# Self-attention of a decoder layer: high and low keys side by side in one product for the first query tile, summed on VectorE

## The chip, the cores and the metric

The kernel runs on one core of a Trainium2 chip. The metric is the device time of one execution in microseconds (us): the median of several executions. TensorE (PE) does matrix products and transposes and has a weight load (PEld) ahead of each product; VectorE (DVE) and ScalarE (ACT) move results out of PSUM and do the elementwise work; GpSimd (POOL) and the DMA queues do the rest. The engines run on their own and meet at semaphores.

## What is computed

A pre-norm decoder layer for 16 sequences of 256 tokens with width 512: self-attention, cross-attention and a mixture of experts, each added to its input. The change lies in self-attention, whose 16 heads share one latent key of 128 columns that is also the value:

```python
k = x @ W_lat + b_lat                                   # (16, 256, 128), one for all heads
q = (x @ W_d + b_d).reshape(Bx, Tx, NH, L)              # 16 heads of 128
q = jnp.transpose(q, (0, 2, 1, 3))
att = jnp.einsum('bhtl,bsl->bhts', q, k) * scale
att = jnp.where(causal[None, None], att, -jnp.inf)
att = jax.nn.softmax(att, axis=-1)
y = jnp.einsum('bhts,bsl->bhtl', att, k)
y = jnp.transpose(y, (0, 2, 1, 3)).reshape(Bx, Tx, NH * L)
return y @ W_proj + b_proj
```

## The kernel before, in words

Every fp32 operand of a product is held as two fp32r parts, a high and a low one. `product` (lines 91 to 95) makes one product of three: high by high (L93), high by low (L94), low by high (L95). Each is a weight load of 128 columns and a matmul. So the left operand's high part is loaded twice, once for L93 and once for L94.

Self-attention is the function `self_attention`. Each engine has its own program, a loop over the 16 sequences (`Fori`), with the heads unrolled inside. The order of work in each engine is written out by hand, and the heads overlap: for h from 1 to 13 TensorE does `query(h + 2)` (the projection of a later head, 12 pairs of weight load and matmul), `probs_t(h)` (three transposes of the probabilities, L538), `scores(h + 1)`, `projected(h - 1)` (six pairs with 512 columns) and `mixed(h)` (probabilities by values, six pairs). Causality is used: the first query tile of 128 rows sees 128 keys, the second 256, so the scores of a head are 128 + 256 = 384 columns (`PK`) of one PSUM bank, `s_ps`, with room for 512.

One head's way through the engines:

- `query`: TensorE fills `q_ps` (shown as a_q_ps or a_x_ps, two buffers in turn), ScalarE writes the high part (L314), VectorE the low part (L397, semaphore `q_lo`).
- `scores` (L525 to L531): TensorE waits for `s_masked` of the head before, then writes `s_ps`, and gives `s_mm`.
- `masked` (L400 to L408) on VectorE: waits for `s_mm` by `hold` (a wait and then an increment of a step semaphore, L85 to L88), then for each query tile one instruction that adds the mask, scales by minus the scale and takes the row minimum: L404 for the first tile (128 columns), L406 for the second (256), which gives `s_masked`. Each is followed by a short read of its accumulator.
- ScalarE takes the exponentials of both tiles with row sums (L320, L322). VectorE's `normalize` takes reciprocals (L413) and scales (L415, L416, semaphore `p_norm`).
- `probs_t`: TensorE waits for `p_norm` and transposes. ScalarE writes the high part (L327), VectorE the low part (L420, `pt_lo`).
- `mixed`: TensorE waits for `pt_lo`, ScalarE and VectorE split the result (L331, L424).

VectorE's order for h from 1 to 13 is `query(h + 2)`, `probs_t(h)`, `masked(h + 1)`, a piece of the next sequence's layer norm for some h, `normalize(h + 1)`, `mixed(h)`. At the end of a sequence the order differs. TensorE puts the transposes of the next sequence's input (L500) ahead of `probs_t(14)`, in the place of a query projection; after `scores(15)`, `projected(13)` and `mixed(14)` come the next sequence's keys (`latent`, L505), which wait for `xt_lo` (L386 on VectorE), and VectorE writes the second half of `xt_lo` after `masked(15)`. Then come `scores(16)` and, after the loop's turn, `scores(1)`: heads 0 and 1 of the next sequence. At that seam VectorE does `mixed(15)`, `masked(16)`, `query(17)`, `normalize(16)`, the two additions of the residual (L474), and after the loop's turn `masked(1)` and `probs_t(0)`; TensorE's `mixed(0)` waits for the last of these.

Of the kernel before, what the change touches and what calls it, by code (L numbers as in the profile page):

```python
# [6 lines left out]
F32 = mybir.dt.float32  # L7
F32R = mybir.dt.float32r
# [3 lines left out]
ALU = mybir.AluOpType  # L12
ACT = mybir.ActivationFunctionType
AX = mybir.AxisListType

P = 128
B, S, D = 16, 256, 512
# [67 lines left out]
def hold(eng, sem, value, step):  # L85

    eng.wait_ge(sem, value)
    eng.sem_inc(step, 1)  # L88


def product(pe, out, lhs, rhs, first, last):

    pe.matmul(out, lhs[0], rhs[0], start=first, stop=False)  # L93
    pe.matmul(out, lhs[0], rhs[1], start=False, stop=False)  # L94
    return pe.matmul(out, lhs[1], rhs[0], start=False, stop=last)  # L95
# [65 lines left out]
def self_attention(nc, x, w_lat, b_lat, w_d, b_d, w_proj, b_proj, causal, ident_in, x1):  # L161

    scale = 1.0 / math.sqrt(L)
    PK = 3 * P
    with ExitStack() as ctx:
        sems = []

        def sb(name, shape, dt=F32):
            return ctx.enter_context(nc.sbuf_tensor("a_" + name, shape, dt))
# [4 lines left out]
        def sem(name):  # L174
            sems.append(ctx.enter_context(nc.semaphore("a_" + name)))
            return sems[-1]

        def parts(name, shape):
            return sb(name + "_hi", shape, F32R), sb(name + "_lo", shape, F32R)
# [8 lines left out]
        bl = sb("bl", [P, 1])  # L188
        bp = sb("bp", [P, D])
        mask = sb("mask", [P, PK])  # L190
# [2 lines left out]
        stats = sb("stats", [P, ST, 8])  # L193
        small = sb("small", [P, 4, ST])
        xt = parts("xt", [P, DC, S])
        kt = parts("kt", [P, S])
        kn = parts("kn", [P, ST, L])
        q = [parts(f"q{n}", [P, S]) for n in range(2)]
        pr = [sb(f"pr{n}", [P, PK]) for n in range(2)]
        top = [sb(f"top{n}", [P, ST]) for n in range(2)]  # L200
        rsum = [sb(f"rsum{n}", [P, ST]) for n in range(2)]
        rinv = [sb(f"rinv{n}", [P, ST]) for n in range(2)]
        pt = parts("pt", [P, PK])
        y = parts("y", [P, S])
        res = sb("res", [P, ST, D])

        s_ps, t_ps, y_ps = (pb(n, [P, 512]) for n in ("s_ps", "t_ps", "y_ps"))
        o_ps = [pb(f"o_ps{n}", [P, D]) for n in range(ST)]
        x_ps = [pb(f"x_ps{n}", [P, 512]) for n in range(2)]
# [6 lines left out]
        ln_chain, xn_ready = sem("ln_chain"), sem("xn_ready")  # L216
        xt_mm, xt_hi, xt_lo = sem("xt_mm"), sem("xt_hi"), sem("xt_lo")
        k_mm, k_hi, k_lo = sem("k_mm"), sem("k_hi"), sem("k_lo")
        kn_mm, kn_ready = sem("kn_mm"), sem("kn_ready")
        res_biased, out_ready = sem("res_biased"), sem("out_ready")  # L220
        sp_step, v_step = sem("sp_step"), sem("v_step")
        q_mm, q_hi, q_lo = sem("q_mm"), sem("q_hi"), sem("q_lo")
        s_mm, s_masked, p_exp, p_inv, p_norm = sem("s_mm"), sem("s_masked"), sem("p_exp"), sem("p_inv"), sem("p_norm")
        t_mm, pt_hi, pt_lo = sem("t_mm"), sem("pt_hi"), sem("pt_lo")
        y_mm, y_hi, y_lo, o_mm = sem("y_mm"), sem("y_hi"), sem("y_lo"), sem("o_mm")

# [56 lines left out]
        @block.scalar  # L283
        def _(act):
            def split(first, last):
                for n in range(first, last):
                    _, hi, _, width = pieces[n]
                    act.wait_ge(raw_in[n % NRAW], 16 * (n // NRAW + 1))
                    act.activation(hi, raw[n % NRAW][:, 0:width], ACT.Copy).then_inc(w_hi, 1)

            act.wait_ge(const_in, 80)
            for s in (q_hi, p_exp, pt_hi, y_hi):
                act.sem_inc(s, SEED)

            def keys(batch):
                for n in range(2):
                    act.wait_ge(xt_mm, batch.done(2, n + 1))
                    act.activation(xt[0][:, 2 * n:2 * n + 2, :].rearrange("p c t -> p (c t)"), x_ps[n][:],
                                   ACT.Copy).then_inc(xt_hi, 1)

            def latent(batch):
                act.wait_ge(k_mm, batch.done(1, 1))
                act.activation(kt[0][:], x_ps[0][:, 0:S], ACT.Identity, bias=bl[:]).then_inc(k_hi, 1)

            def latent_rows(batch):
                act.wait_ge(kn_mm, batch.done(1, 1))
                for n in range(2):
                    last = act.activation(kn[n][:].rearrange("p t l -> p (t l)"), x_ps[0][:, n * S:(n + 1) * S],
                                          ACT.Copy)
                last.then_inc(kn_ready, 1)  # L310

            def query(unit, h, head):
                act.wait_ge(q_mm, unit.done(h))
                act.activation(q[h % 2][0][:], q_ps[h % 2][:, 0:S], ACT.Identity,  # L314
                               bias=bd[:, head:head + 1]).then_inc(q_hi, 1)

            def exps(unit, h):
                act.wait_ge(s_masked, unit.done(h))
                n = h % 2
                act.activation(pr[n][:, 0:P], pr[n][:, 0:P], ACT.Exp, bias=top[n][:, 0:1], scale=-1.0,  # L320
                               accum_out=rsum[n][:, 0:1])
                act.activation(pr[n][:, P:PK], pr[n][:, P:PK], ACT.Exp, bias=top[n][:, 1:2], scale=-1.0,  # L322
                               accum_out=rsum[n][:, 1:2]).then_inc(p_exp, 1)

            def probs_t(unit, h):
                act.wait_ge(t_mm, unit.done(h))
                act.activation(pt[0][:], t_ps[:, 0:PK], ACT.Copy).then_inc(pt_hi, 1)  # L327

            def mixed(unit, h):
                act.wait_ge(y_mm, unit.done(h))  # L330
                act.activation(y[0][:], y_ps[:, 0:S], ACT.Copy).then_inc(y_hi, 1)  # L331

            first, unit = Batch(Values(act), 0), Unit(Values(act))
            split(0, 3)
            keys(first)
            split(3, 1 + DC)
            latent(first)
            query(unit, 0, 0)
            query(unit, 1, 1)
            split(1 + DC, 3 + DC)  # L340
            exps(unit, 0)
            latent_rows(first)
            split(3 + DC, len(pieces))
            with act.Fori(0, B) as i:
                val = Values(act, i)
                unit, nxt = Unit(val), Batch(val, 1)
                probs_t(unit, 0)
                exps(unit, 1)
                query(unit, 2, 2)
                mixed(unit, 0)  # L350
                for h in range(1, H - 2):
                    query(unit, h + 2, h + 2)
                    probs_t(unit, h)
                    exps(unit, h + 1)
                    mixed(unit, h)
                keys(nxt)
                probs_t(unit, H - 2)
                exps(unit, H - 1)
                mixed(unit, H - 2)
                latent(nxt)  # L360
                probs_t(unit, H - 1)
                query(unit, H, 0)
                mixed(unit, H - 1)
                exps(unit, H)
                query(unit, H + 1, 1)
                latent_rows(nxt)

        @block.vector
        def _(v):
# [3 lines left out]
                        split_lo(v, n)  # L373

            v.wait_ge(const_in, 80)
            for s in (q_lo, s_masked, p_inv, p_norm, pt_lo, y_lo, out_ready, ln_chain):
                v.sem_inc(s, SEED)

            def norm(batch):
# [9 lines left out]

            def latent(batch):  # L390
                v.wait_ge(k_hi, batch.done(1, 1))
                v.scalar_tensor_tensor(kt[1][:], x_ps[0][:, 0:S], bl[:], kt[0][:].bitcast(F32), ALU.add,
                                       ALU.subtract).then_inc(k_lo, 1)

            def query(unit, h, head):
# [4 lines left out]
            def masked(unit, h):  # L400
                n = h % 2
                hold(v, s_mm, unit.done(h), v_step)

                v.tensor_tensor_reduce(out=pr[n][:, 0:P], in0=s_ps[:, 0:P], in1=mask[:, 0:P], scale=-scale, scalar=3e38,  # L404
                                       op0=ALU.add, op1=ALU.min, accum_out=top[n][:, 0:1])
                v.tensor_tensor_reduce(out=pr[n][:, P:PK], in0=s_ps[:, P:PK], in1=mask[:, P:PK], scale=-scale,  # L406
                                       scalar=3e38, op0=ALU.add, op1=ALU.min,
                                       accum_out=top[n][:, 1:2]).then_inc(s_masked, 1)  # L408

            def normalize(unit, h):  # L410
                n = h % 2
# [78 lines left out]
        def _(pe):  # L490
# [34 lines left out]
            def scores(unit, h):  # L525
                n = h % 2
                pe.wait_ge(s_masked, unit.done(h - 1))
                pe.wait_ge(q_lo, unit.done(h))
                product(pe, s_ps[:, 0:P], [w[:, 0:P] for w in q[n]], [w[:, 0:P] for w in kt], True, True)
                product(pe, s_ps[:, P:PK], [w[:, P:S] for w in q[n]], [w[:, :] for w in kt], True,  # L530
                        True).then_inc(s_mm, 1)  # L531

            def probs_t(unit, h):
                n = h % 2
# [1580 lines left out]
```

## Time and profile before

| | us |
|---|---|
| median of 3 executions | 3340.86 (3337.12 to 3343.9) |
| the profiled execution | 3328.25 |
| its span, first to last instruction | 3326.4 |
| TensorE matmul busy | 3102.9 (93%) |
| TensorE weight load busy | 2908.0 (87%) |
| VectorE busy | 2132.9 (64%) |
| ScalarE busy | 1585.6 (48%) |

The page of the profile gives busy times, the span in slices with the clock granted to TensorE, and the costliest groups of instructions. The timeline lists instructions in order of time with start, duration, engine, line, operands, and in brackets the idle time of that engine just before and what ended it. Self-attention's 16 sequences lie between about 30 and 1252 us of the span.

### The profile page before, as it was taken

To read this page: it belongs to the slowest core of one execution; us is meant where nothing else is said; L and a number is where in the kernel's file an instruction comes from. 1 tells how busy PE (TensorE), PEld (TensorE's weight loads), DVE (VectorE), ACT (ScalarE), POOL (GpSimd) and SP (SyncE) were. 2 spreads that over 40 slices of the span, in tenths; PEclk is the share of its full clock that TensorE was granted. 3 is DMA by queue.
4 is the path that set the end of the run, shared out by engine and by line. 5 is a ranking of instruction groups with operands and counts; after the bars stand their busy time and mean duration, and the time that the engine had idled before them with its cause. 6 is when DMAs were issued, how large, how long until landed. Compare 5 with 4: busy or idle time off the path is not lost. (4 is left out here: it accounts for less than half of the span.)

```text
span 3326.4 us, 64821 instructions
## 1 busy us (share of the span) xinstructions
PE 3102.9 (93%) x22252; PEld 2908.0 (87%) x22252; DVE 2132.9 (64%) x7109; ACT 1585.6 (48%) x4443; POOL 559.5 (17%) x606
## 2 busy tenths in 40 slices
PE   5999999999999994999999999999999997898498
PEld 5999999999999993999999999999999996786497
DVE  5666666666666664677777777777777775676133
ACT  4544545545454553555454545455555544342254
POOL 1000000000000000222222222222222221003566
PEclk8999999999999997999999999999999998598799
DMA  3000000000000005000000000000000003312466
GB/s 130 20 19 19 19 19 25 32 19 19 19 19 19 19 19 169 1 25 25 25 25 25 25 25 25 7 18 25 25 25 25 25 25 116 125 44 82 149 156 155
DMA packets 86431, 148.77 MB, mean 45 GB/s; under 512 B 9934, under 2 KB 23630, under 8 KB 85888
## 3 DMA queue, kind: packets, MB, share of 16 engines
q1 hardware_dynamic: 76240, 131.46, 11.3%
q0 software_dynamic: 10160, 16.93, 2.4%
q8 instruction: 15, 0.25, 0.0%
q14 instruction: 16, 0.13, 0.0%
HBM read 96.96 MB, written 60.70 MB: 47 GB/s over the span
## 5 line engine op out<-in xcount | busy, mean ns | idle before, releaser
L1112 POOL TENSOR_TENSOR b_qr_lo<-b_tq,b_qr_hi 128x256 fp32r<-128x256 f32 x258 | 190.1, 737 | 1105.7 <-ACT b_qr_hi L880 1105.7
L894 ACT ACTIVATE b_pt_hi<-b_t_ps 128x512 fp32r<-128x512 f32 x256 | 153.3, 599 | 322.0 <-PE b_t_ps L1213 321.1
L996 DVE CUSTOM_DVE_ANT_0 b_pr<-b_s_ps,b_mask 128x256 f32<-128x256 f32 x514 | 197.7, 422 | 157.0 <-PE b_s_ps L95 150.6
L888 ACT ACTIVATE b_pr<-b_pr,b_top 128x256 f32<-128x256 f32 x514 | 257.5, 502 | 7.5 <-DVE b_top L996 6.2
L320 ACT ACTIVATE a_pr<-a_pr,a_top 128x128 f32<-128x128 f32 x257 | 103.4, 402 | 291.2 <-DVE a_top L406 291.2
L486 POOL TENSOR_TENSOR a_res<-a_res,a_bp 128x512 f32<-128x512 f32 x32 | 40.8, 1299 | 1112.2 <-DMA a_res<-in_x 1112.2
L988 DVE TENSOR_TENSOR b_q_lo<-b_qa_ps,b_q_hi 128x256 fp32r<-128x256 f32 x258 | 109.5, 424 | 158.1 <-ACT b_q_hi L882 158.1
L1007 DVE TENSOR_SCALAR b_pr<-b_pr,b_rinv 128x256 f32<-128x256 f32 x514 | 203.7, 438 | 9.1
L898 ACT ACTIVATE b_z_hi<-b_z_ps 128x256 fp32r<-128x256 f32 x256 | 98.6, 385 | 230.3 <-PE b_z_ps L95 228.7
L95 PE MATMUL a_o_ps<-a_wp_hi,a_y_lo 128*128 128x512 f32 x512 | 202.6, 396 | 0.0
L95 PE MATMUL b_o_ps<-b_wvo_hi,b_z_lo 128*128 128x512 f32 x512 | 201.7, 394 | 0.0
L93 PE MATMUL a_o_ps<-a_wp_hi,a_y_hi 128*128 128x512 f32 x512 | 201.6, 394 | 0.0
L94 PE MATMUL a_o_ps<-a_wp_lo,a_y_hi 128*128 128x512 f32 x512 | 201.3, 393 | 0.0
L94 PE MATMUL b_o_ps<-b_wvo_lo,b_z_hi 128*128 128x512 f32 x512 | 200.8, 392 | 0.0
L93 PE MATMUL b_o_ps<-b_wvo_hi,b_z_hi 128*128 128x512 f32 x512 | 200.3, 391 | 0.0
L93 PE MATMUL a_s_ps<-a_kt_hi,a_q_hi 128*128 128x128 f32 (+1 forms) x514 | 164.6, 320 | 14.9 <-DVE a_wp_lo L249 14.9
L1012 DVE TENSOR_TENSOR b_pt_lo<-b_t_ps,b_pt_hi 128x512 fp32r<-128x512 f32 x256 | 174.5, 682 | 0.9
L93 PE MATMUL b_s_ps<-b_kt_hi,b_q_hi 128*128 128x256 f32 x514 | 148.4, 289 | 14.1 <-DVE b_kr_lo L976 7.7
L93 PE MATMUL b_z_ps<-b_pt_hi,b_kn_hi 128*128 128x256 f32 x512 | 146.1, 285 | 11.5 <-DVE b_pt_lo L1012 11.5
L93 PE MATMUL a_q_ps<-a_xt_hi,a_wd_hi 128*128 128x256 f32 x516 | 153.4, 297 | 2.4 <-issue 2.4
L1213 PE MATMUL b_t_ps<-b_ident,b_pr 128*128 128x128 f32 x1024 | 153.7, 273 | 0.2 <-DVE b_pr L1007 0.2
L93 PE MATMUL a_x_ps<-a_xt_hi,a_wd_hi 128*128 128x256 f32 x516 | 151.1, 293 | 0.0
(366 smaller groups left out, 11621.3 us busy)
## 6 DMA issues: line engine op xcount, KB each, us to landing
e_xin<-xg SPq DMA_DIRECT2D x8, 1300.0 KB, 9.9
xg<-s_zeros SPq DMA_DIRECT2D x7, 1300.0 KB, 15.9
a_xin<-in_x SPq DMA_DIRECT2D x17, 512.0 KB, 3.5
b_xin<-x SPq DMA_DIRECT2D x17, 512.0 KB, 3.6
b_ctr<-in_ctx_t SPq DMA_DIRECT2D x17, 512.0 KB, 4.5
a_res<-in_x SPq DMA_DIRECT2D x16, 512.0 KB, 4.3
x<-a_res SPq DMA_DIRECT2D x16, 512.0 KB, 2.7
b_res<-x SPq DMA_DIRECT2D x16, 512.0 KB, 5.5
```

Of the source, the lines that this page charges most:

```text
L93: pe.matmul(out, lhs[0], rhs[0], start=first, stop=False)
L94: pe.matmul(out, lhs[0], rhs[1], start=False, stop=False)
L95: return pe.matmul(out, lhs[1], rhs[0], start=False, stop=last)
L320: act.activation(pr[n][:, 0:P], pr[n][:, 0:P], ACT.Exp, bias=top[n][:, 0:1], scale=-1.0, accum_out=rsum[n][:, 0:1])
L888: last = act.activation(pr[n][:, t, :], pr[n][:, t, :], ACT.Exp, bias=top[n][:, t:t + 1], scale=-1.0, accum_out=rsum[n][:, t:t + 1])
L894: act.activation(pt[0][:].rearrange("p k t -> p (k t)"), t_ps[:], ACT.Copy).then_inc(pt_hi, 1)
L988: v.tensor_tensor(q[h % 2][1][:], qa_ps[:, 0:S], q[h % 2][0][:].bitcast(F32), ALU.subtract).then_inc(qa_lo, 1)
L996: last = v.tensor_tensor_reduce(out=pr[n][:, t, :], in0=s_ps[:, t * S:(t + 1) * S], in1=mask[:, t, :], scale=-scale, scalar=3e38, op0=ALU.add,
L1007: last = v.tensor_scalar(pr[n][:, t, :], pr[n][:, t, :], rinv[n][:, t:t + 1], None, ALU.mult)
L1012: v.tensor_tensor(pt[1][:].rearrange("p k t -> p (k t)"), t_ps[:], pt[0][:].rearrange("p k t -> p (k t)").bitcast(F32), ALU.subtract).then ...
L1112: g.tensor_tensor(qr[h % 2][1][:], tq[h % 2][:], qr[h % 2][0][:].bitcast(F32), ALU.subtract).then_inc(qr_lo, 1)
L1213: last = pe.transpose(t_ps[:, at:at + P], pr[n][:, t, k * P:(k + 1) * P], ident[:])
```

## The change

The high and low keys become one tile `kt2` of two rows of 256 columns. For the first query tile, the product of the high queries takes both rows' first 128 columns at once, as a moving operand of 2 by 128 columns, into columns 0 to 255 of `s_ps`: high keys in the first 128, low keys in the second. The product of the low queries by the high keys is added to the first 128. The second tile's three products stay as they are, but write columns 256 to 511. On VectorE a new instruction adds the second range of 128 columns to the mask, into a new tile `part`, and gives a new semaphore `s_part`; the second tile's instruction follows; then VectorE waits for `s_part` by `hold`, and the first tile's instruction, now last, adds `part` in place of the mask.

```diff
-        kt = parts("kt", [P, S])
+        kt2 = sb("kt", [P, 2, S], F32R)
+        kt = kt2[:, 0, :], kt2[:, 1, :]
...
+        part = sb("part", [P, P])
...
-                v.tensor_tensor_reduce(out=pr[n][:, 0:P], in0=s_ps[:, 0:P], in1=mask[:, 0:P], scale=-scale, scalar=3e38,
-                                       op0=ALU.add, op1=ALU.min, accum_out=top[n][:, 0:1])
-                v.tensor_tensor_reduce(out=pr[n][:, P:PK], in0=s_ps[:, P:PK], in1=mask[:, P:PK], scale=-scale,
-                                       scalar=3e38, op0=ALU.add, op1=ALU.min,
-                                       accum_out=top[n][:, 1:2]).then_inc(s_masked, 1)
+                v.tensor_tensor(part[:], s_ps[:, P:S], mask[:, 0:P], ALU.add).then_inc(s_part, 1)
+                v.tensor_tensor_reduce(out=pr[n][:, P:PK], in0=s_ps[:, S:2 * S], in1=mask[:, P:PK], scale=-scale,
+                                       scalar=3e38, op0=ALU.add, op1=ALU.min, accum_out=top[n][:, 1:2])
+                hold(v, s_part, unit.done(h), v_step)
+                v.tensor_tensor_reduce(out=pr[n][:, 0:P], in0=s_ps[:, 0:P], in1=part[:], scale=-scale, scalar=3e38,
+                                       op0=ALU.add, op1=ALU.min, accum_out=top[n][:, 0:1]).then_inc(s_masked, 1)
...
-                product(pe, s_ps[:, 0:P], [w[:, 0:P] for w in q[n]], [w[:, 0:P] for w in kt], True, True)
-                product(pe, s_ps[:, P:PK], [w[:, P:S] for w in q[n]], [w[:, :] for w in kt], True,
-                        True).then_inc(s_mm, 1)
+                pe.matmul(s_ps[:, 0:S].rearrange("p (n s) -> p n s", n=2), q[n][0][:, 0:P], kt2[:, :, 0:P], start=True,
+                          stop=False)
+                pe.matmul(s_ps[:, 0:P], q[n][1][:, 0:P], kt[0][:, 0:P], start=False, stop=True)
+                product(pe, s_ps[:, S:2 * S], [w[:, P:S] for w in q[n]], kt, True, True).then_inc(s_mm, 1)
```

## Rows read from the trace of the kernel before

**Rows 1.** The page's part 1: busy time of each engine.
```profile
PE 3102.9 (93%) x22252; PEld 2908.0 (87%) x22252; DVE 2132.9 (64%) x7109; ACT 1585.6 (48%) x4443; POOL 559.5 (17%) x606
```

**Rows 2.** Windows view, 15 sequences of self-attention: busy time (count), PEclk.
```profile
100.00:1250.00 1150.00, 1146.78 (x8416) 1075.75 (x8416) 730.90 (x2804) 576.02 (x1785) 38.31 (x30) 1.00 0.06 21
```

**Rows 3.** Waits view, 100 to 1250 us, TensorE's rows: us in total, times, longest.
```profile
PEld a_y_ps L93 <- issue: 4.9, 15, 0.3
PEld a_t_ps L538 <- issue: 4.2, 16, 0.3
```

**Rows 4.** Timeline, weight loads of one head's scores: start us, duration us, engine, line.
```profile
604.46 0.19 PEld L93 LDWEIGHTS a_s_ps<-a_kt_hi,a_q_hi 128*128 128x128 f32 x1
604.57 0.19 PEld L94 LDWEIGHTS a_s_ps<-a_kt_lo,a_q_hi 128*128 128x128 f32 x1
...
605.03 0.19 PEld L95 LDWEIGHTS a_s_ps<-a_kt_hi,a_q_lo 128*128 128x128 f32 x1
605.15 0.19 PEld L93 LDWEIGHTS a_o_ps<-a_wp_hi,a_y_hi 128*128 128x128 f32 x1
```

**Rows 5.** Timeline, the same head: from one query projection's last matmul to the next.
```profile
604.12 0.29 PE L95 MATMUL a_q_ps<-a_xt_hi,a_wd_lo 128*128 128x256 f32 x1
...
604.95 0.48 DVE L397 SCALAR_TENSOR_TENSOR a_q_lo<-a_q_ps,a_bd,a_q_hi 128x256 fp32r<-128x256 f32 x1 [0.88 <-ACT a_q_hi L314]
...
605.35 0.55 DVE L420 TENSOR_TENSOR a_pt_lo<-a_t_ps,a_pt_hi 128x384 fp32r<-128x384 f32 x1
...
605.81 0.28 DVE L404 CUSTOM_DVE_ANT_0 a_pr<-a_s_ps,a_mask 128x128 f32<-128x128 f32 x1
...
606.02 0.42 DVE L406 CUSTOM_DVE_ANT_0 a_pr<-a_s_ps,a_mask 128x256 f32<-128x256 f32 x1
...
606.48 0.40 ACT L320 ACTIVATE a_pr<-a_pr,a_top 128x128 f32<-128x128 f32 x1 [1.19 <-DVE a_top L406]
...
607.50 0.17 DVE L413 RECIPROCAL a_rinv<-a_rsum 128x2 f32<-128x2 f32 x1 [0.45 <-ACT a_pr L322]
...
607.91 0.35 DVE L416 TENSOR_SCALAR a_pr<-a_pr,a_rinv 128x256 f32<-128x256 f32 x1
...
608.64 0.28 PE L95 MATMUL a_x_ps<-a_xt_hi,a_wd_lo 128*128 128x256 f32 x1
...
608.66 0.35 PEld L538 LDWEIGHTS a_t_ps<-a_ident,a_pr 128*128 128x128 f32 x3
```

**Rows 6.** Timeline, the end of a sequence: the transposes of head 14, the keys.
```profile
639.52 0.35 DVE L416 TENSOR_SCALAR a_pr<-a_pr,a_rinv 128x256 f32<-128x256 f32 x1
...
639.98 0.31 PEld L538 LDWEIGHTS a_t_ps<-a_ident,a_pr 128*128 128x128 f32 x3 [0.26 <-issue]
...
642.12 0.69 DVE L386 TENSOR_TENSOR a_xt_lo<-a_x_ps,a_xt_hi 128x512 fp32r<-128x512 f32 x1
...
643.03 0.19 PEld L93 LDWEIGHTS a_x_ps<-a_xt_hi,a_wl_hi 128*128 128x128 f32 x1
```

**Rows 7.** Timeline, the seam between two sequences, from head 16's scores to head 0's values.
```profile
648.95 0.42 DVE L424 TENSOR_TENSOR a_y_lo<-a_y_ps,a_y_hi 128x256 fp32r<-128x256 f32 x1 [1.45 <-ACT a_y_hi L331]
648.96 0.28 PE L95 MATMUL a_s_ps<-a_kt_hi,a_q_lo 128*128 128x256 f32 x1
...
649.43 0.29 DVE L404 CUSTOM_DVE_ANT_0 a_pr<-a_s_ps,a_mask 128x128 f32<-128x128 f32 x1
...
652.54 1.28 DVE L474 TENSOR_TENSOR a_res<-a_o_ps,a_res 128x512 f32<-128x512 f32 x2
...
653.74 0.28 DVE L404 CUSTOM_DVE_ANT_0 a_pr<-a_s_ps,a_mask 128x128 f32<-128x128 f32 x1
...
654.29 0.56 DVE L420 TENSOR_TENSOR a_pt_lo<-a_t_ps,a_pt_hi 128x384 fp32r<-128x384 f32 x1
...
654.96 0.19 PEld L93 LDWEIGHTS a_y_ps<-a_pt_hi,a_kn_hi 128*128 128x128 f32 x1 [0.32 <-issue]
```

**Rows 8.** Timeline, the first layer norm: a `hold` on a semaphore of VectorE itself.
```profile
8.46 1.29 DVE L117 BATCH_NORM_STATS2 a_stats<-a_xin 128x6 f32<-128x512 f32 x2 [8.46 <-DMA a_bp<-in_b_proj]
9.89 0.25 DVE L127 BATCH_NORM_AGGREGATE a_stats<-a_stats 128x2 f32<-128x6 f32 x2
```

More of the change, by code:

```diff
@@ L223, in self_attention @@
         s_mm, s_masked, p_exp, p_inv, p_norm = sem("s_mm"), sem("s_masked"), sem("p_exp"), sem("p_inv"), sem("p_norm")
+        s_part = sem("s_part")
         t_mm, pt_hi, pt_lo = sem("t_mm"), sem("pt_hi"), sem("pt_lo")
@@ L302, in latent @@
                 act.wait_ge(k_mm, batch.done(1, 1))
-                act.activation(kt[0][:], x_ps[0][:, 0:S], ACT.Identity, bias=bl[:]).then_inc(k_hi, 1)
+                act.activation(kt[0], x_ps[0][:, 0:S], ACT.Identity, bias=bl[:]).then_inc(k_hi, 1)
             def latent_rows(batch):
@@ L375, in _ @@
             v.wait_ge(const_in, 80)
-            for s in (q_lo, s_masked, p_inv, p_norm, pt_lo, y_lo, out_ready, ln_chain):
+            for s in (q_lo, s_part, s_masked, p_inv, p_norm, pt_lo, y_lo, out_ready, ln_chain):
                 v.sem_inc(s, SEED)
@@ L391, in latent @@
                 v.wait_ge(k_hi, batch.done(1, 1))
-                v.scalar_tensor_tensor(kt[1][:], x_ps[0][:, 0:S], bl[:], kt[0][:].bitcast(F32), ALU.add,
+                v.scalar_tensor_tensor(kt[1], x_ps[0][:, 0:S], bl[:], kt[0].bitcast(F32), ALU.add,
                                        ALU.subtract).then_inc(k_lo, 1)
```

## The prediction

> **What bounds the kernel now.** I read the page first. TensorE is busy for 93% of the span and VectorE for 64% [rows 1]: look for work taken from TensorE, and for what VectorE's free time is needed for. The windows view then shows the stage that changes: TensorE is busy for 1146.78 of 1150 us, at a granted clock of 1.00, which is the 2.4 GHz level [rows 2]. The waits view says where TensorE's few pauses lie: about 0.3 us once per sequence ahead of a `mixed`, and about 0.26 us once per sequence ahead of a group of transposes [rows 3]. So for most heads the end is set by how fast TensorE gets through its pairs of weight load and matmul, and at two places of each sequence by a chain through VectorE. The timeline gives both: the pace of the pairs [rows 4], one steady head [rows 5], the end of a sequence [rows 6] and the seam [rows 7].
>
> **TensorE's part.** The scores' six pairs take 0.69 us from weight load to weight load (604.46 to 605.15). A pair with a 128-column matmul takes 0.11 us (604.57 less 604.46), one with 256 columns 0.12 us (605.15 less 605.03), and 3 x 0.11 + 3 x 0.12 is the 0.69 [rows 4]. The change replaces three pairs of 0.11 by one of 0.12 and one of 0.11: 0.10 us less for each head. No row shows a moving operand of two ranges; the nearest are the 256-column pairs, and the bounds are 0.12 us (nothing for the second range) and 0.22 us (as long as the two pairs that it replaces). I take 0.12, since 256 columns are read and written either way.
>
> A rule speaks against this saving. A 128-column pair costs nearly as much as a 256-column one here [rows 4]. The Trainium skill, "TensorE: Matmul & The Clock Gate", section "Back-to-back issue gap", gives a spacing of N/2.4 + 2.5 ns for a matmul of N columns; since 384 columns are streamed before and after, the change would by it save only the 2.5 ns of one matmul. The same page's section "LDWEIGHTS (loading the stationary operand)" gives columns/1.2, or 107 ns for 128, and the trace's 0.11 us agrees with this one: the load sets the pace of short pairs, and a load is what the change takes away.
>
> **VectorE's part.** `masked` gets a third instruction, 128 columns from PSUM. In the trace the next instruction starts 0.21 us after a 128-column one (606.02 less 605.81), and 0.46 us after the 384-column low part (605.81 less 605.35), whose 256 further columns would, at the 0.14 us per 128 by which L406 and L404 differ, leave 0.18 us [rows 5]. I take 0.20 us. The new wait on `s_part` stands ahead of the first tile's instruction; behind it wait `s_masked`, the exponentials, `normalize` and `probs_t`. A `hold` on VectorE's own semaphore lets the next instruction start 0.14 us after the end of the one waited for (9.89 less 9.75) [rows 8]. The new addition should last 0.28 us as L404 does, so the wait is over at 0.28 + 0.14 = 0.42 us from its start, while the 256-column instruction between keeps VectorE until 0.20 + 0.34 = 0.54 us. The wait costs nothing, with 0.12 us of cover. The accumulator reads only change places.
>
> **Who waits for the 0.20 us.** In a steady head I measure from the last matmul of a query projection, at 604.12 [rows 5]. VectorE splits the query at 604.95 and the transposed probabilities at 605.35, then does `masked` at 605.81; the exponentials start at 606.48, the reciprocals at 607.50, and `p_norm` comes at 607.91 + 0.35 = 608.26, which is 4.14 us. TensorE's weight load starts 0.11 us after what VectorE finished (654.29 + 0.56 to 654.96; 639.52 + 0.35 to 639.98) [rows 6, 7]. So head h's transposes could start 4.25 us after the projection; they start at 4.54 (608.66), 0.02 behind the next projection's last matmul (608.64). The period is 608.64 less 604.12, 4.52 us.
>
> After the change the chain allows 4.25 + 0.20 = 4.45 us and TensorE's own work 4.54 less 0.10, 4.44. They meet. A delay at the transposes doesn't delay the projection ahead of them, from which the next chain starts, so two periods together take TensorE's 4.40 (from transposes to the next projection's end) and the chain's 4.45: 4.425 us each. Saved: 0.095 us for each of the 12 heads whose scores lie in this pattern (heads 2 to 13), 1.14 us per sequence.
>
> The other four groups of scores save nothing, because a chain sets the pace there:
> - Head 14: its transposes already wait for `p_norm` (639.87 + 0.11 = 639.98) [rows 6]. The chain gains 0.20, less 0.01 of delay carried in: +0.19.
> - Head 15: the second `xt_lo` stands behind `masked(15)`. It ends at 642.81, could release the keys at 642.92, and they start at 643.03 [rows 6]. With 0.20 more, +0.09.
> - The seam: `mixed(0)` starts 0.11 us behind `pt_lo` [rows 7]. Behind it is an unbroken row of VectorE and ScalarE work back to `masked(16)`, which starts 0.19 us after the scores (648.96 + 0.28 to 649.43); these come 0.10 sooner, and by y_lo's start at 648.95 VectorE is free in time. The residual additions at 652.54 run into `masked(1)` at 653.74. Both `masked` lie in the row: -0.10 + 0.20 + 0.20 = +0.30. TensorE's two shorter groups there only lengthen its wait.
>
> Sum per sequence: -1.14 + 0.19 + 0.09 + 0.30 = -0.56 us, times 16 is -9.0 us. The merged key tile moves no instruction. The profiled execution, 3328.25 us (span 3326.4 and 1.85 around it), would become 3319.3. The median of the runs shown lies 12.6 us higher; the same change from it gives 3331.9, which I round to 3332.
>
> How the sum moves if VectorE's part is off: each 0.05 us more costs 0.025 x 12 + 0.05 x 4 = 0.50 us per sequence, 8 us in all, so at 0.25 us the change is worth about 1 us. At 0.16 us the gain is 15 us.
>
> **The rivals.**
> 1. *Nothing is late: the whole of TensorE's saving is kept.* 16 x 16 x 0.10 = 26 us, 3315. For it: TensorE hardly waits now. Against it: the chains at the seam and at head 14 have no slack at all. Chance 0.12.
> 2. *Slower: VectorE's row grows by more than the instruction's 0.20 us.* The place is the `hold` on `s_part` or the step from one instruction to the next. If the wait is taken up only when the 256-column instruction has ended, the first tile's starts at 0.42 + 0.14 in place of 0.34 after it, 0.22 us more. The four chain places then add 4 x 0.22, and a steady head takes at least (4.40 + 4.67)/2 = 4.535: 0.88 + 0.58 + 0.18 = 1.64 us per sequence, +26 us, 3367. If only the new instruction costs its full 0.28 us, it is 0.08 more: -9 + 13 = +4 us, 3345. It turns to a loss from 0.06 us beyond the 0.20. Against it: `masked` itself stands behind a `hold` and starts before the 0.55 us low part has ended [rows 5]. Chance 0.16 for all of it. In the rows an instruction starts before the one ahead of it has ended. The Trainium skill, "VectorE: DVE Perf Modes", section "The DRAIN you can't avoid", says that the next instruction doesn't start until the pipe is empty, unless it isn't held; if the new instruction is held, that is the case of 0.28 us, and 605.81 against 605.35 + 0.55 shows that `masked` so far is not.
> 3. *The change doesn't do what it says: the product of two ranges takes 0.10 us more.* Then steady heads keep 4.52, and the rest is +0.20 + 0.09 + 0.40: 0.69 x 16 = +11 us, 3352. This is also what the rule of columns alone would give. Chance 0.07, since the trace's pairs follow the load.
>
> **How the numbers follow.** The forecast has 0.55, with its own range 3325 to 3340 (0.16 to 0.25 us on VectorE). The remaining 0.10 are small misses on both sides that end within 0.2%. A measurement can tell 0.2% (6.7 us) from no change. Of the forecast's 0.55, 0.37 lie below -6.7 us. Faster: 0.37 + 0.12 + 0.01 = 0.50. Same: 0.18 + 0.10 + 0.04 = 0.32. Slower: 0.07 + 0.11 = 0.18. The range goes down to 3317, which leaves out most of rival 1, and up to 3352, which leaves out the long waits of rival 2.
>
> **What would show it.** In the profile after: five pairs of scores in 0.59 us; the new addition followed after 0.20 us, and the first tile's instruction 0.34 us behind the second's; a steady period of 4.42 to 4.43 us; the pause ahead of head 14's transposes at 0.5 us in place of 0.26, and of `mixed(0)` at about 0.8 in place of 0.3; a sequence shorter by 0.56 us. I am wrong if the last instruction of `masked` starts later than 0.56 us from its beginning, if the scores take more than 0.6 us, or if TensorE waits less than 0.1 us behind VectorE.

## The result: slower, with a pause at every turn of the loop

| | before | after |
|---|---|---|
| median of the runs | 3338.99 us (3334.27 to 3343.9, 4 runs) | 3412.59 us (3405.73 to 3418.4, 4 runs) |
| the profiled execution's span | 3326.4 us | 3406.3 us |
| ratio, 95% interval | | 1.0223 (1.0197 to 1.0249) |

The forecast was 3332 us with a range to 3352: the change costs 74 us in place of bringing 7 to 9. The page after, its lines of busy time, granted clock and DMA queues:

```profile
PE 3110.3 (91%) x21995; PEld 2910.8 (85%) x21995; DVE 2188.5 (64%) x7366; ACT 1560.1 (46%) x4443; POOL 559.2 (16%) x606
...
PEclk8999999999999998899999999999999998698799
...
q14 instruction: 93, 0.75, 0.1%
```

TensorE has its 257 pairs fewer (21995 against 22252 in [rows 1]) and VectorE its 257 instructions more. Queue q14, of the kind `instruction`, brings code; before the change the same line of the page read 16 packets and 0.13 MB. So 77 packets of 8 KB were added, about five for each of the 16 sequences. From 100 to 1250 us the queue moves nothing before the change, and after it this (the DMA view):

```profile
q14 instruction: 70, 0.57, 0.2%
```

The windows view of [rows 2], after:

```profile
100.00:1250.00 1150.00, 1086.23 (x7638) 1015.29 (x7637) 731.25 (x2849) 517.65 (x1668) 35.47 (x28) 0.97 0.06 20
```

TensorE is idle for 64 of 1150 us, where it was idle for 3, and its mean clock is 0.97. The waits view says for whom (us in total, times, longest; same stretch as [rows 3], up to 1290 us):

```profile
PEld a_y_ps L93 <- issue: 65.3, 15, 4.5
PE a_y_ps L93 <- DVE a_pt_lo L424: 62.8, 15, 4.4
DVE a_pt_lo L424 <- issue: 27.0, 15, 1.9
DVE a_part L407 <- issue: 25.3, 15, 1.9
PEld a_t_ps L543 <- issue: 8.2, 15, 0.6
```

Once per sequence TensorE waits 4.2 us ahead of `mixed(0)`, and VectorE itself stands still twice for nothing that the profile shows. The timeline of one seam, where the loops turn (compare [rows 7]):

```profile
610.42 1.28 DVE L478 TENSOR_TENSOR a_res<-a_o_ps,a_res 128x512 f32<-128x512 f32 x2
...
613.30 0.29 DVE L407 TENSOR_TENSOR a_part<-a_s_ps,a_mask 128x128 f32<-128x128 f32 x1 [1.60 <-issue]
613.51 0.42 DVE L408 CUSTOM_DVE_ANT_0 a_pr<-a_s_ps,a_mask 128x256 f32<-128x256 f32 x1
...
613.85 0.29 DVE L411 CUSTOM_DVE_ANT_0 a_pr<-a_s_ps,a_part 128x128 f32<-128x128 f32 x1
...
616.04 0.56 DVE L424 TENSOR_TENSOR a_pt_lo<-a_t_ps,a_pt_hi 128x384 fp32r<-128x384 f32 x1 [1.90 <-issue]
...
616.75 0.55 PE L93 MATMUL a_y_ps<-a_pt_hi,a_kn_hi 128*128 128x256 f32 x1 [4.20 <-DVE a_pt_lo L424]
```

The first pause is ahead of the loop body's first arithmetic, the second ahead of the body's tenth instruction. Nothing is waited for: the scores were done before 611 and the transposed probabilities at 611.7. Close to the start of each of the two a packet of q14 is on its way (one in the DMA view of 611 to 612 us, one in that of 614 to 615). The second cost is TensorE's clock. Late in TensorE's 4.2 us of idleness it falls from the 2.4 GHz level to the 1.2 GHz one (windows view; the last three columns are granted clock, DMA share, GB/s):

```profile
612.00:616.70 4.70, 0.55 (x5) 0.35 (x4) 1.50 (x7) 1.34 (x5) 0.00 (x0) 0.93 0.30 114
616.00:616.70 0.70, 0.00 (x0) 0.00 (x0) 0.66 (x2) 0.00 (x0) 0.00 (x0) 0.52 0.03 6
616.70:620.00 3.30, 3.25 (x15) 3.28 (x16) 1.34 (x5) 0.39 (x1) 0.00 (x0) 0.50 0.94 308
620.00:624.00 4.00, 4.00 (x19) 3.71 (x18) 1.89 (x7) 1.30 (x4) 2.47 (x2) 0.64 0.02 9
628.00:640.00 12.00, 12.00 (x92) 11.38 (x91) 7.05 (x31) 6.00 (x21) 0.00 (x0) 1.00 0.00 0
```

A steady head, though, does what the prediction says (timeline; the weight loads answer to [rows 4], the rest to [rows 5]):

```profile
643.92 0.19 PEld L533 LDWEIGHTS a_s_ps<-a_kt,a_q_hi 128*128 128x128 f32 x1
644.03 0.19 PEld L535 LDWEIGHTS a_s_ps<-a_kt,a_q_lo 128*128 128x128 f32 x1
...
644.50 0.19 PEld L93 LDWEIGHTS a_o_ps<-a_wp_hi,a_y_hi 128*128 128x128 f32 x1
...
645.27 0.28 DVE L407 TENSOR_TENSOR a_part<-a_s_ps,a_mask 128x128 f32<-128x128 f32 x1
645.47 0.42 DVE L408 CUSTOM_DVE_ANT_0 a_pr<-a_s_ps,a_mask 128x256 f32<-128x256 f32 x1
...
645.81 0.29 DVE L411 CUSTOM_DVE_ANT_0 a_pr<-a_s_ps,a_part 128x128 f32<-128x128 f32 x1
```

Five pairs of scores take 0.58 us (were 0.69), the new addition is followed after 0.20 us, and the instruction behind the `hold` starts 0.34 us after the one ahead of it, so the wait is hidden.

### The profile page after: what moved, and what is told of

It is laid out like the page before. It is cut to its first block and busy times, and to the rows that moved or that the text cites. A ratio compares the mean times of both kernels' runs of the same rounds, so it can differ in the third digit from the quotient of the medians.

```text
span 3406.3 us, 64823 instructions
## 1 busy us (share of the span) xinstructions
PE 3110.3 (91%) x21995; PEld 2910.8 (85%) x21995; DVE 2188.5 (64%) x7366; ACT 1560.1 (46%) x4443; POOL 559.2 (16%) x606
## 5 line engine op out<-in xcount | busy, mean ns | idle before, releaser
L93 PE MATMUL a_y_ps<-a_pt_hi,a_kn_hi 128*128 128x256 f32 (+1 forms) x512 | 134.2, 262 | 62.8 <-DVE a_pt_lo L424 62.8
L93 PEld LDWEIGHTS a_y_ps<-a_pt_hi,a_kn_hi 128*128 128x128 f32 x512 | 99.8, 195 | 75.6 <-issue 65.3
L424 DVE TENSOR_TENSOR a_pt_lo<-a_t_ps,a_pt_hi 128x384 fp32r<-128x384 f32 x256 | 140.8, 550 | 33.6 <-issue 27.0
L93 PE MATMUL a_x_ps<-a_xt_hi,a_wd_hi 128*128 128x256 f32 x516 | 159.3, 309 | 0.0
```

The costliest lines, as they stand in the source:

```text
L424: v.tensor_tensor(pt[1][:], t_ps[:, 0:PK], pt[0][:].bitcast(F32), ALU.subtract).then_inc(pt_lo, 1)
```

## The experiments

**The theories.** The built program has 1150 instructions for VectorE before the change and 1185 after, 32 of the 35 more in the loop body (per head one addition and one `hold`): 245 become 277. The program's 1150 instructions are 73,600 bytes, 64 each. *Theory A*: code is fetched in blocks, and at the turn of the loop VectorE must fetch again what it no longer holds; whether it does depends on where the body lies against the blocks. *Theory B*: the body is too long, wherever it lies. *Theory C*: a dependency stalls VectorE, through the new wait or the merged tile. The Trainium skill, page "Runtime: NRT & Kernel Launch", section "Instruction fetch mechanics", has a rule of theory A's kind: most engines hold 32 KiB of code, or 512 instructions, refilled in blocks of 16 KiB, and a taken branch whose target isn't among the two held blocks forces a fetch before execution goes on. The q14 line and the pauses bear out the second half; the size of a block is tested below.

Beside the medians I give for each run the length of self-attention in its profile, from the first to the last transposes of the input (L500 before the change): 13.7 to 1243.0, 1229.3 us, before; 1310.2 us after.

**Moving the code.** `pad16` is the kernel after with instructions that run once:

```diff
             split(3 + DC, len(pieces))
+            for _ in range(16):
+                v.sem_inc(v_step, 1)
             with v.Fori(0, B) as i:
```

> The kernel after, with 16 increments of VectorE's step semaphore put ahead of self-attention's loop, where they run once; nothing waits for them. Theory A (code fetch by position): VectorE's loop body grew from 245 to 277 instructions of its program, and at each turn of the loop its code must be fetched again, because the body now begins some 9 instructions ahead of a fetch boundary (the second pause in the trace after comes at the body's tenth instruction) and ends past a later one. 16 instructions more ahead of it move the whole body behind that boundary: the two pauses of 1.6 and 1.9 us per sequence go, the packets of the instruction queue q14 fall from 93 to about 16, and the time becomes what the forecast gave for a kernel without this cost, 3319 to 3335 us, a ratio to the kernel before of 0.994 to 1.000. Theory B (size alone): a body of 277 instructions doesn't fit, wherever it lies; then nothing changes and it stays at 3410 us, ratio 1.022. Theory C (dependencies: the new wait on s_part or the merged key tile stalls VectorE at the seam): also no change, 3410 us.

Measured: 3409.3 us, ratio 1.0233 (1.022 to 1.0247). As a time this is theory B's and C's number, and as a profile it is theory A's: self-attention takes 1217.0 us, 12.3 less than before the change, and has no pause that ends by issue. The 92 packets of q14 and the pauses have moved to cross-attention, of which the change touches no line (waits of VectorE from 1340 us on, and a turn of that loop):

```profile
DVE b_pr L1003 <- issue: 61.0, 30, 2.6
```

```profile
1516.17 0.42 DVE L1003 CUSTOM_DVE_ANT_0 b_pr<-b_s_ps,b_mask 128x256 f32<-128x256 f32 x1 [1.44 <-issue]
...
1519.24 0.42 DVE L1003 CUSTOM_DVE_ANT_0 b_pr<-b_s_ps,b_mask 128x256 f32<-128x256 f32 x1 [2.64 <-issue]
```

Theories B and C fall here: the same 277 instructions with the same wait run without a pause, and an unchanged loop pauses because its code was moved.

`pad6` is the same with 6 in place of 16:

```diff
+            for _ in range(6):
+                v.sem_inc(v_step, 1)
```

> The same with 6 increments in place of 16. The body still begins ahead of the boundary, so by theory A self-attention keeps its two pauses at each turn, and the second comes earlier in the body, at the fourth instruction or so (between the first tile's instructions of masked) in place of the tenth. Theories B and C: the second pause stays at the low part of the probabilities. It also tells how large a fetched block is: with blocks of 128 instructions (the packets of q14 are 8 KB each), cross-attention's loop of 267, which lies 6 instructions further along too, now reaches into one block more and should pause at each of its 16 turns as well: q14 packets near 170 and about 60 us more, 3470 us; with blocks of 256 it is left alone: 3405 us and some 93 packets.

Measured (one execution): 3428.53 us, self-attention 1322.9 us, 93 packets. The second pause came earlier in the body, as theory A has it:

```profile
DVE a_pr L408 <- issue: 37.5, 15, 2.6
DVE a_part L407 <- issue: 23.9, 15, 1.6
```

It now stands ahead of the body's fourth instruction. The body begins at number 64 of VectorE's program after the change, and at 70 here; ten instructions into the one and four into the other is number 73 both times. A boundary lies there. Cross-attention had no pauses, which the expectation took as the sign of blocks of 256. This was wrong: it placed that loop by counting on from self-attention's boundary, and `pad16` shows the boundary elsewhere. There the body begins at 474, and the second pause, ahead of the fifth instruction, puts a boundary at 478. The two are 405 apart, which is no multiple of 128 or 256. So places counted in the built program hold within one loop but not from one loop to the other, and why is not known; 478 is read from this pause alone.

**The same length without the change.** `b_in32` is the kernel before with 32 instructions more in the body:

```diff
             def mixed(unit, h):
                 v.wait_ge(y_hi, unit.done(h))
                 v.tensor_tensor(y[1][:], y_ps[:, 0:S], y[0][:].bitcast(F32), ALU.subtract).then_inc(y_lo, 1)
+                for _ in range(2):
+                    v.sem_inc(v_step, 1)
```

> The kernel before, computing as it did, with two increments of the step semaphore behind each head's last VectorE instruction, where VectorE is idle for 0.9 us: the body has 277 instructions, as many as after the change, with neither the new product nor the new addition nor the new wait. Theories A and B: code fetches at every turn (q14 packets near 93 in place of 16), two pauses at the seam, some 60 to 75 us slower than the kernel before, 3400 to 3415 us. Theory C: no pause; at most a few us for the increments, 3335 to 3345 us.

Measured: 3380.69 us, ratio 1.0149 (1.0133 to 1.0164), self-attention 1275.3 us, q14:

```profile
q14 instruction: 92, 0.75, 0.1%
```

So 46 us (of self-attention's length) come with nothing of the change's work. It is less than the 60 to 75 us expected: TensorE's wait ahead of `mixed(0)` is 2.2 us at the longest here, not 4.4, and only one pause of VectorE counts as ended by issue:

```profile
DVE a_pr L404 <- issue: 25.5, 15, 1.9
...
PE a_y_ps L93 <- DVE a_pt_lo L420: 29.3, 15, 2.2
```

The second fetch lies where VectorE waits anyway. The boundary is 12 instructions into the body there, not 9; a packet of q14 is on its way between 128.6 and 129.5 us, and in this time VectorE waits for ScalarE, as long as before the change (655.79, also 0.94):

```profile
130.10 0.48 DVE L397 SCALAR_TENSOR_TENSOR a_q_lo<-a_q_ps,a_bd,a_q_hi 128x256 fp32r<-128x256 f32 x1 [0.94 <-ACT a_q_hi L314]
```

`b_in32_pad24` adds 24 increments ahead of the loop to that:

```diff
+            for _ in range(24):
+                v.sem_inc(v_step, 1)
```

> The same 277-instruction body, moved by 24 increments ahead of the loop. Theory A: the pauses and the packets go (q14 back to about 16) and the time is that of the kernel before within 0.3%, 3330 to 3350 us. Theory B: as the run without the 24, 3400 to 3415 us.

Measured (one execution): 3330.55 us, self-attention 1229.0 us, 17 packets. The 50 us are gone with the same body.

`b_in16` has one increment per head in place of two:

```diff
+                for _ in range(1):
+                    v.sem_inc(v_step, 1)
```

> The kernel before with one increment of the step semaphore behind each head's last VectorE instruction, 261 instructions in the body: half of the run with two. If the cost came with each instruction, half of its 50 us: 3357 us. Theory A: the body still ends short of the boundary, so no pauses, q14 near 17 packets, and the time of the kernel before within 0.3%.

Measured (one execution): 3339.32 us, self-attention 1229.8 us, 16 packets. Sixteen instructions cost nothing and 32 cost 46 us: a step, not a slope.

**How large a block is.** `pad128` is the kernel after with 128 increments ahead of the loop:

```diff
+            for _ in range(128):
+                v.sem_inc(v_step, 1)
```

> The kernel after with 128 increments ahead of self-attention's loop: the body begins 119 instructions past the boundary that split it, so it runs from 10 instructions ahead of a boundary of 128 into a fourth block of 128, as in the kernel after, but only from one block of 256 into the next. Blocks of 256, two held: no pauses in self-attention, q14 near 17 packets in all. Blocks of 128, as the 8 KB packets suggest, with the same limit as shown so far: two pauses at each turn again, q14 near 93 and some 80 us. The 128 increments themselves run once and lie beside the load of the weights.

Measured (one execution): 3417.12 us, self-attention 1311.5 us, and the kernel after's pauses at the same instructions:

```profile
DVE a_pt_lo L424 <- issue: 26.7, 15, 1.9
DVE a_part L407 <- issue: 25.3, 15, 1.9
```

A move by 128 instructions changes nothing, so the pattern repeats with 128, which blocks of 256 would not do. A finer pattern, of 64 say, would repeat too; that the block is 128 rests on the packets, 8 KB at 64 bytes to an instruction. The page cited above has 256 to a block; page and measurement differ here, and the measurement decides. With boundaries each 128 from 73 and from 478, the places of the loop bodies in the built programs sort the runs (`pe_only`, `dve_only` and `exp2first`, below, lie as before, as `pad24` and one place behind `wait`, and have no such pauses either; the runs without pauses have 16 to 18 packets):

| run | self-attention's body | blocks touched | cross-attention's body | blocks touched | pauses |
|---|---|---|---|---|---|
| before | 61 to 305 | 3 | 423 to 689 | 3 | none |
| after | 64 to 340 | 4 | 458 to 724 | 3 | self |
| pad6 | 70 to 346 | 4 | 464 to 730 | 3 | self |
| pad16 | 80 to 356 | 3 | 474 to 740 | 4 | cross |
| pad24 | 88 to 364 | 3 | 482 to 748 | 3 | none |
| pad128 | 192 to 468 | 4 | 586 to 852 | 3 | self |
| b_in16 | 61 to 321 | 3 | 439 to 705 | 3 | none |
| b_in32 | 61 to 337 | 4 | 455 to 721 | 3 | self |
| b_in32_pad24 | 85 to 361 | 3 | 479 to 745 | 3 | none |
| wait | 63 to 323 | 3 | 441 to 707 | 3 | none |

A loop of VectorE that touches three blocks turns without a pause; one that touches four fetches about five at each turn. Why the limit is three, and not the four that would make the 512 instructions of the page, nothing here shows. Nor does the limit hold for TensorE: its body in self-attention has 611 instructions in the kernel before, and TensorE's longest pause there is 0.3 us [rows 3].

**The change without this cost.** `pad24` is the kernel after with 24:

```diff
+            for _ in range(24):
+                v.sem_inc(v_step, 1)
```

> The kernel after with 24 increments of the step semaphore ahead of self-attention's loop. The run with 16 took self-attention's pauses away (self-attention 12 us shorter than in the kernel before, first to last transposes of the input) but brought two pauses per turn to cross-attention's loop: its body of 267 instructions now began two instructions ahead of a boundary. 24 move both bodies clear of one. Theory A (position of each loop body against the fetch boundaries): no pause that ends by issue on VectorE in either loop, q14 back to about 17 packets, and the change at its own worth: 9 to 13 us faster than the kernel before, ratio 0.996 to 0.997. If what cost 90 us in cross-attention is some other effect of extra instructions, it stays slow here too, near 3410 us, ratio 1.02.

Measured: 3325.6 us, ratio 0.996 (0.9945 to 0.9975): faster, by 0.4%. Self-attention takes 1218.3 us, 11.0 less than before. Its rows at the two chain places (waits of TensorE, against [rows 3]):

```profile
PEld a_y_ps L93 <- issue: 10.2, 15, 0.7
PEld a_t_ps L545 <- issue: 8.9, 16, 0.6
```

`wait` takes the instructions out of the body instead. `masked` begins with an addition now, and that can carry the wait itself:

```diff
             def masked(unit, h):
                 n = h % 2
-                hold(v, s_mm, unit.done(h), v_step)
+                v.wait_ge(s_mm, unit.done(h))
```

> The kernel after, where masked waits for s_mm by a plain wait, which rides on the new addition, in place of hold, which is an instruction of its own: the body falls from 277 to 261 instructions and nothing stands ahead of the loop. Theory A: the body still begins 10 instructions ahead of the first boundary, but now ends short of the one that it ran across; no pauses, q14 near 17 packets, 9 to 15 us faster than the kernel before, ratio 0.995 to 0.997, some us of it from the seam, where masked(16) starts 0.19 us behind its scores with a hold. The size theory would put it at the same, so this run is a way out and no test between them.

Measured: 3323.78 us, ratio 0.9961 (0.9947 to 0.9975), 16 packets. The loss is mended by 16 instructions fewer. The few us expected from the seam don't show: it can't be told from `pad24`.

**The two parts apart.** `pe_only` is the kernel before with the change's TensorE part and key tile; VectorE's two instructions stay, and the second reads columns 256 to 511. It leaves the low keys' part out of the first tile's sum:

```diff
-                product(pe, s_ps[:, 0:P], [w[:, 0:P] for w in q[n]], [w[:, 0:P] for w in kt], True, True)
+                pe.matmul(s_ps[:, 0:S].rearrange("p (n s) -> p n s", n=2), q[n][0][:, 0:P], kt2[:, :, 0:P], start=True,
+                          stop=False)
+                pe.matmul(s_ps[:, 0:P], q[n][1][:, 0:P], kt[0][:, 0:P], start=False, stop=True)
```

> TensorE's part alone: the product of two ranges and five pairs per head, the merged key tile, and VectorE's two instructions as before the change. The low keys' part of the first query tile's scores is computed and then left out of the sum. VectorE's program keeps its 1150 instructions and places. By the prediction's chains: 0.10 us for each of the 12 steady heads, nothing for head 14, 0.10 for head 15, 0.10 at the seam: 1.4 us per sequence, 22 us in all, ratio 0.993 to 0.994. If the product of two ranges takes as long as two: no gain, ratio 1.000.

Measured: 3312.11 us, ratio 0.992 (0.9905 to 0.9935), self-attention 24.9 us shorter. The product of two ranges costs no more than one of 256 columns.

`dve_only` is `pad24` with the first tile's scores in three products again:

```diff
-                pe.matmul(s_ps[:, 0:S].rearrange("p (n s) -> p n s", n=2), q[n][0][:, 0:P], kt2[:, :, 0:P], start=True,
-                          stop=False)
+                pe.matmul(s_ps[:, P:S], q[n][0][:, 0:P], kt[1][:, 0:P], start=True, stop=True)
+                pe.matmul(s_ps[:, 0:P], q[n][0][:, 0:P], kt[0][:, 0:P], start=True, stop=False)
                 pe.matmul(s_ps[:, 0:P], q[n][1][:, 0:P], kt[0][:, 0:P], start=False, stop=True)
```

> VectorE's part alone: the three instructions and the wait of the change, but TensorE does the first tile's scores in three 128-column products again, the low keys' into the second range; with the 24 increments ahead of the loop, so that the code's place costs nothing. By the prediction's chains: steady heads keep their pace, +0.20 at head 14, +0.09 at head 15, +0.40 at the seam: 0.69 us per sequence, 11 us slower, ratio 1.003. If the new wait on s_part were exposed, 0.2 us more in each chain: 1.006 or more.

Measured: 3349.55 us, ratio 1.003 (1.0016 to 1.0043), self-attention 8.9 us longer. Both parts lie at what the chains gave, and their sum, 24.9 less 8.9, leaves 16.0 us where the two together gave 11.0. They don't simply add. The prediction's account of a steady head would explain it: with the shorter scores the chain through VectorE, slack in `dve_only`, becomes late as well. No run separates this.

**A better version.** `exp2first` is `wait` with a semaphore `s_second` of its own for the second tile:

```diff
-                                       scalar=3e38, op0=ALU.add, op1=ALU.min, accum_out=top[n][:, 1:2])
+                                       scalar=3e38, op0=ALU.add, op1=ALU.min,
+                                       accum_out=top[n][:, 1:2]).then_inc(s_second, 1)
...
+                act.wait_ge(s_second, unit.done(h))
+                act.activation(pr[n][:, P:PK], pr[n][:, P:PK], ACT.Exp, bias=top[n][:, 1:2], scale=-1.0,
+                               accum_out=rsum[n][:, 1:2])
                 act.wait_ge(s_masked, unit.done(h))
                 act.activation(pr[n][:, 0:P], pr[n][:, 0:P], ACT.Exp, bias=top[n][:, 0:1], scale=-1.0,
-                               accum_out=rsum[n][:, 0:1])
-                act.activation(pr[n][:, P:PK], pr[n][:, P:PK], ACT.Exp, bias=top[n][:, 1:2], scale=-1.0,
-                               accum_out=rsum[n][:, 1:2]).then_inc(p_exp, 1)
+                               accum_out=rsum[n][:, 0:1]).then_inc(p_exp, 1)
```

> The version with the plain wait (261 instructions), and on top of it a second semaphore given by the second tile's instruction in masked, so that ScalarE takes the exponentials of the second tile while VectorE still does the first tile's sum; the exponentials change places. The chain from masked to the exponentials is then 0.20 + 0.42 us and a semaphore in place of 0.20 + 0.34 + 0.29, about as long as before the change (0.21 + 0.42), so the 0.20 us that the new addition costs leaves all four chains. Expected: the gain of TensorE's part alone, less little: 20 to 27 us faster than the kernel before, ratio 0.992 to 0.994. If the 0.20 us are not what separates the change (0.996) from TensorE's part alone (0.992), it stays at 0.996.

Measured: 3313.97 us, ratio 0.9939 (0.9924 to 0.9955), self-attention 21.8 us shorter than before the change. The timeline of a head:

```profile
609.02 0.28 DVE L408 TENSOR_TENSOR a_part<-a_s_ps,a_mask 128x128 f32<-128x128 f32 x1
...
609.68 0.51 ACT L323 ACTIVATE a_pr<-a_pr,a_top 128x256 f32<-128x256 f32 x1 [1.17 <-DVE a_top L409]
```

The exponentials start 0.66 us after `masked`; it was 0.67 before the change (606.48 less 605.81) [rows 5] and 0.87 after it. But the exponentials now begin with the longer ones, and the reciprocals behind both show what the chain as a whole has gained. They start 1.69 us after `masked` before the change (607.50 less 605.81), 1.89 after it (647.16 less 645.27) and 1.75 here:

```profile
610.77 0.17 DVE L419 RECIPROCAL a_rinv<-a_rsum 128x2 f32<-128x2 f32 x1 [0.45 <-ACT a_pr L326]
```

So 0.14 of the 0.20 us has left the chain. Against `wait`, which differs only in the second semaphore and the order of the exponentials, self-attention is 13.2 us shorter (1207.5 against 1220.7).

## Why the prediction was wrong

**The step that failed** is VectorE's part. It priced the added instructions by their time and asked only who waits for it. It left out that they are code: nothing in the sum stands for 32 more instructions in a body that the loop comes back to 15 times. "The wait costs nothing, with 0.12 us of cover" holds for the timeline of a steady head and missed this, and rival 2, the slower side, looked for the loss in the `hold` or the step from one instruction to the next. The seam, forecast at +0.30 us with a wait of about 0.8 us ahead of `mixed(0)`, had one of 4.2 us. The kernel before showed none of it: its body touches three blocks, and 23 instructions more would still have fitted (305 + 23 is 328, the last ahead of the boundary at 329).

**What it costs.** Self-attention is 91.9 us longer after the change (1310.2) than in `pad24` (1218.3). TensorE's waits for `pt_lo` account for 55.1 of it (62.8 less 7.7). The lower clock accounts for the rest. The windows view of self-attention, after and `pad24`:

```profile
13.80:1324.00 1310.20, 1218.91 (x8542) 1139.87 (x8543) 835.06 (x3191) 591.85 (x1873) 49.87 (x34) 0.96 0.07 24
13.60:1231.90 1218.30, 1182.63 (x8543) 1105.23 (x8543) 831.01 (x3191) 589.24 (x1873) 50.07 (x34) 0.99 0.07 25
```

For the same instructions TensorE is busy 36.3 us longer, at a clock of 0.96 in place of 0.99.

**Steps that held**, by `pad24` and the two parts:
- TensorE's 0.10 us per head: 0.69 us became 0.58. The weight load sets the pace of short pairs, and what takes a load away brings its 0.11 us though the columns stay 384. The rule of columns that the prediction set against this is given in its section of the Trainium skill for a matmul on its own, and these are pairs of load and matmul.
- VectorE's 0.20 us, and the hidden wait.
- The steady period of 4.425 us: in `pad24` the transposes of neighbouring heads start 4.42 to 4.45 us apart (577.28, 581.70, 586.12; 608.16, 612.59, 617.04).
- The pauses at head 14 and at `mixed(0)`: 0.6 and 0.7 us, forecast 0.5 and 0.8.
- The sum of these terms: 0.56 us per sequence forecast, 0.69 measured (11.0 / 16). TensorE's part alone was put at 22 us and measured 24.9 in the profile; VectorE's alone at 11 and 8.9. So without the fetches the change is worth 0.4%, a little more than forecast.

One number of the working is off. At 0.16 us on VectorE a steady head would be held by TensorE's own 4.42 us (4.52 less 0.10), so the chain's further 0.04 us buys little there. The gain would then be about 12.5 us and not 15. It changes nothing in the outcome.

## What to carry to other kernels

Count the instructions that a change adds to a loop body, and where the body lies in its engine's program, not only their time; near the limit a gain of 0.1 us per head turns into a loss of 5 us per turn, and the loop that pays may be one that wasn't touched. The signs are packets on the instruction queue at every turn of a loop, idle time that ends by issue at the first instructions of a body, and a second pause that moves when dead instructions are put ahead of the loop. A wait that can ride on an instruction saves one of them; in time, `wait` and `pad24` were the same. Where a chain through another engine has no slack, hand over each part when it is done (`exp2first` also put the longer one first; the order by itself was not tried).

## What was not expected of the hardware

- VectorE's code comes in blocks of 128 instructions, and a loop is free of fetches as long as it touches three of them: 261 and even 277 instructions ran free, and 277 and 267 did not, by place alone.
- A fetch at the turn costs about 1.6 us (1.44 in the row of `pad16`, 1.6 to 1.7 as the mean of 15 in the kernel after, `pad6` and `b_in32`), and a second one, when the body runs into the next block, 1.8 (the mean in the kernel after) to 2.6 us, or nothing where VectorE waits at that place anyway (`b_in32`).
- TensorE's clock came down to the 1.2 GHz level within 4.2 us without work and was at 0.50 for the first 3.3 us of the work after it. Over self-attention the idleness cost 55.1 us and the lower clock 36.3 more.
